# Cross-attention with a quantised FFN: the seams behind attention and behind up are reordered

### What does this kernel compute?

```python
# x: 8 x 128 x 512, context: 8 x 128 x 512, 32 heads over 4 kv groups, head size 128
x = x + attention(layernorm(x), context) @ Wo        # keys and values from context and normalised x

def act_qdq(x):                                      # over the WHOLE tensor, 16 bits
    mn, mx = minimum(min(x), 0), maximum(max(x), 0)
    scale = maximum((mx - mn) / 65535, 1e-12)
    zp = clip(round(-mn / scale), 0, 65535)
    return (clip(round(x / scale) + zp, 0, 65535) - zp) * scale

# wg, wu, wd: weights quantised to 4 bits in blocks of 32 (512 -> 1376 -> 512)
xq   = act_qdq(layernorm(x))
up   = act_qdq(xq @ wu.T);  gate = act_qdq(xq @ wg.T)
gate = act_qdq(gate * fixed_qdq(sigmoid(gate)))
o    = act_qdq(gate * up)
x    = x + o @ wd.T
```

### What does the change do?

In the last attention steps TensorE transposes the normalised tiles (X2_AT), and ScalarE copies them, at the end of a step and not before the projection; VectorE applies the second layer norm at the start of the odd steps and takes the extremes of y at the steps of EXT_AT. The last batch's extremes go ahead of its normalisation. Between attention and gate the two columns of partition extremes are turned into one partition, so one reduction and one matmul spread them, without the product with the identity. VectorE, no longer ScalarE, forms the high parts of xq; chunk 0 of the first tokens is rounded, split and multiplied in halves. Behind up the last tile is made and evacuated in two halves, all gate products are rounded before up, the first product comes in halves, eleven minimum reductions become three behind all products, the first three pieces of oq get their high part at once, and the counts of warm matmuls go from 12, 12, 16 to 15, 14, 10.

```diff
-P_FIRST = 8
+LOWEST = ((0, 4), (4, 8), (8, FT))
+XQ_PIECES = [(0, 0, 256), (0, 256, 512)] + [(c, 0, 512) for c in range(1, HC)] + [(c, 512, 1024) for c in range(HC)]
+EXT_AT = {51: 0, 53: 1, 55: 2, 57: 3, 61: 4, 62: 5, 63: 6}
@@ TensorE, attention steps @@
-                for b in X2_AT.get(t, ()):
-                    transpose_x2(b)
                 if t >= 1:
                     project(t - 1)
...
                 head_out(t)
                 if f < STEPS:
                     q_second(f)
+                for b in X2_AT.get(t, ()):
+                    transpose_x2(b)
             project(STEPS - 1)
-            keep_warm(12)
+            keep_warm(15)
+
+            pe.wait_ge(worst_out, 1)
+            nc.tensor.transpose(banks[SC][0:1, 0:P], worst[:, 0:1], ident[:, :])
+            nc.tensor.transpose(banks[SC][0:1, P:2 * P], worst[:, 1:2], ident[:, :]).then_inc(x_turned, 1)
+            pe.wait_ge(ones_set, 1)
+            pe.wait_ge(x_top, 1)
+            nc.tensor.matmul(banks[SC + 1][:, 0:2], ones[0:1, :], x_worst[0:1, 0:2], start=True, stop=True).then_inc(x_spread, 1)
             transpose_x2(B - 1)
-
-            pe.wait_ge(worst_out, 1)
-            nc.tensor.transpose(banks[SC][0:2, 0:P], worst[:, :], ident[:, :]).then_inc(x_turned, 1)
-            pe.wait_ge(ones_set, 1)
-            pe.wait_ge(x_diag, 1)
-            nc.tensor.matmul(banks[SC + 1][:, 0:2], ones[0:2, :], x_worst[0:2, 1:3], start=True, stop=True).then_inc(x_spread, 1)
-            keep_warm(12)
+            keep_warm(14)
@@ TensorE, gate and up @@
-            for c in range(HC):
-                pe.wait_ge(xq_lo, c + 1)
+            for half in range(2):
+                pe.wait_ge(xq_lo, half + 1)
+                for t in range(3):
+                    for n, (i, j) in enumerate(((0, 0), (0, 1), (1, 0))):
+                        nc.tensor.matmul(banks[t][:, half * 256:half * 256 + 256], wgu[:, t, i, 0:P],
+                                         xq[:, j, 0, half * 256:half * 256 + 256], start=half == 0 and n == 0, stop=False)
+            for c in range(1, HC):
+                pe.wait_ge(xq_lo, c + 2)
...
+                if n < 2 * FT - 1:
+                    for c in range(HC):
+                        mm = ffn_part(1, n // FT, n % FT, c, UP_BANK(n))
+                    mm.then_inc(u_mm, 1)
+            for half in range(2):
+                pe.wait_ge(u_free, 2 * FT + half - 8)
                 for c in range(HC):
-                    mm = ffn_part(1, n // FT, n % FT, c, UP_BANK(n))
+                    for n, (i, j) in enumerate(((0, 0), (0, 1), (1, 0))):
+                        mm = nc.tensor.matmul(banks[UP_BANK(2 * FT - 1 + half)][:, 0:256],
+                                              wgu[:, 2 * FT - 1, i, c * P:(c + 1) * P],
+                                              xq[:, j, c, 512 + half * 256:768 + half * 256],
+                                              start=c == 0 and n == 0, stop=c == HC - 1 and n == 2)
                 mm.then_inc(u_mm, 1)
-            pe.wait_ge(u_free, 2 * FT)
+            pe.wait_ge(u_free, 2 * FT + 1)
             pe.wait_ge(worst_out, 5)
-            keep_warm(16)
+            keep_warm(10)
@@ ScalarE @@
-                for b in X2_AT.get(t, ()):
-                    copy_x2(b)
                 act.wait_ge(pv_mm, t + 1)
...
                 if f < STEPS:
                     q_upper(f)
+                for b in X2_AT.get(t, ()):
+                    copy_x2(b)
             copy_x2(B - 1)
...
-            for i in range(2 * HC):
-                c, th = i % HC, i // HC
-                rounded(x2t_i[:, c, th * 512:(th + 1) * 512], x2t[:, c, th * 512:(th + 1) * 512], QX).then_inc(xq_round, 1)
-                if i >= 1:
-                    xq_half(i - 1)
-            xq_half(2 * HC - 1)
+            for c, first, end in XQ_PIECES:
+                rounded(x2t_i[:, c, first:end], x2t[:, c, first:end], QX).then_inc(xq_round, 1)
...
-            for t in range(P_FIRST):
+            for t in range(FT):
                 p_rounded(t)
             act.wait_ge(q_inv, 4)
-            for t in range(FT):
+            rounded(up_i[:, 0, 0:512], up[:, 0, 0:512], QU).then_inc(u_round, 1)
+            rounded(up_i[:, 0, 512:TOK], up[:, 0, 512:TOK], QU).then_inc(u_round, 1)
+            for t in range(1, FT):
                 rounded(up_i[:, t, :], up[:, t, :], QU).then_inc(u_round, 1)
-                if t + P_FIRST < FT:
-                    p_rounded(t + P_FIRST)
...
-                if i >= 1:
+                if i < 3:
+                    oq_half(i)
+                elif i >= 4:
                     oq_half(i - 1)
@@ VectorE @@
-                if b == B - 1:
-                    y_extremes(b)
...
-                if b < B - 1:
-                    y_extremes(b)
-
+            def ln2_extremes(b):
+                y_extremes(b)
+                dve.wait_ge(ln2_rstd, b + 1)
                 dve.wait_ge(y_ext_out, b + 1)
                 nc.vector.tensor_scalar(stats[:, QX, :, b], y_ext[:, b, :], mv[:, b, 0:1], rstd[:, b:b + 1],
...
                 if t + 1 < STEPS:
                     p_lower(t + 1)
+                if final and t % QUADS >= 3 and t % 2 == 1:
+                    ln2_apply(t % QUADS // 2 - 1)
...
-                if final and t % QUADS >= 2 and t % 2 == 0:
-                    ln2_apply(t % QUADS // 2 - 1)
+                if t in EXT_AT:
+                    ln2_extremes(EXT_AT[t])
             nc.vector.memset(ones, 1.0).then_inc(ones_set, 1)
             add_y(STEPS - 1)
             ln2_stats(B - 1)
-            ln2_apply(B - 1)
+            ln2_extremes(B - 1)
...
             worst_of(QX, B)
+            ln2_apply(B - 1)
             dve.wait_ge(x_turned, 1)
-            nc.vector.tensor_reduce(x_worst[0:2, 0:1], banks[SC][0:2, 0:P], AX.X, ALU.max).then_inc(x_top, 1)
-            dve.wait_ge(x_top, 1)
-            nc.vector.tensor_scalar(x_worst[0:2, 1:3], ident[0:2, 0:2], x_worst[0:2, 0:1], None, ALU.mult).then_inc(x_diag, 1)
+            nc.vector.tensor_reduce(x_worst[0:1, 0:2], banks[SC][0:1, 0:2 * P].rearrange("p (n k) -> p n k", n=2),
+                                    AX.X, ALU.max).then_inc(x_top, 1)
...
-            for i in range(2 * HC):
-                c, cols = i % HC, slice((i // HC) * 512, (i // HC) * 512 + 512)
+            for i, (c, first, end) in enumerate(XQ_PIECES):
+                dve.wait_ge(xq_round, i + 1)
+                nc.vector.tensor_scalar(xq[:, 0, c, first:end], x2t_i[:, c, first:end], 0.5, None, ALU.mult).then_inc(xq_hi, 1)
                 dve.wait_ge(xq_hi, i + 1)
-                lo(xq[:, 1, c, cols], x2t_i[:, c, cols], xq[:, 0, c, cols], 0.5).then_inc(xq_lo, 1)
+                lo(xq[:, 1, c, first:end], x2t_i[:, c, first:end], xq[:, 0, c, first:end], 0.5).then_inc(xq_lo, 1)
...
-            for n in range(FT + 1, 2 * FT):
+            for n in range(FT + 1, 2 * FT - 1):
                 evacuate(up, QU, n, UP_BANK(n), u_mm, u_free)
+            evacuate_half(0)
+            evacuate_half(1)
...
-            product(0)
-            for t in range(FT):
-                if t + 1 < FT:
-                    product(t + 1)
-                dve.wait_ge(o_prod, t + 1)
-                nc.vector.tensor_reduce(stats[:, QO, 1, t:t + 1], up[:, t, :], AX.X, ALU.min, negate=True).then_inc(o_stat, 1)
+            dve.wait_ge(p_round, FT)
+            product(0, 0, 512, FT, 1)
+            product(0, 512, TOK, 0, 2).then_inc(o_prod, 1)
+            for t in range(1, FT):
+                product(t, 0, TOK, t, t + 2).then_inc(o_prod, 1)
+            for k, (first, end) in enumerate(LOWEST):
+                dve.wait_ge(o_prod, end)
+                nc.vector.tensor_reduce(stats[:, QO, 1, k:k + 1], up[:, first:end, :], AX.XY, ALU.min, negate=True).then_inc(o_stat, 1)
```

More of the change, by code:

```diff
@@ L205, in build @@
         ones_set = sem("ones_set")
-        x_turned, x_top, x_diag, x_spread = (sem(n) for n in ("x_turned", "x_top", "x_diag", "x_spread"))
+        x_turned, x_top, x_spread = (sem(n) for n in ("x_turned", "x_top", "x_spread"))
         worst_out, worst_red, q_inv, dve_chain = (sem(n) for n in ("worst_out", "worst_red", "q_inv", "dve_chain"))
@@ L534, in _ @@
             for c in range(HC):
-                pe.wait_ge(xq_lo, HC + c + 1)
+                pe.wait_ge(xq_lo, HC + c + 2)
                 mm = ffn_part(0, 1, 0, c, 0)
@@ L1017, in _, with evacuate_half @@
             chain(nc.vector.tensor_scalar(qc[:, QX, 9:10], qc[:, QX, 3:4], 2.0 / W_SCALE, None, ALU.mult))
-            for i in range(2 * HC):
-                c, cols = i % HC, slice((i // HC) * 512, (i // HC) * 512 + 512)
+            for i, (c, first, end) in enumerate(XQ_PIECES):
+                dve.wait_ge(xq_round, i + 1)
+                nc.vector.tensor_scalar(xq[:, 0, c, first:end], x2t_i[:, c, first:end], 0.5, None, ALU.mult).then_inc(xq_hi, 1)
                 dve.wait_ge(xq_hi, i + 1)
-                lo(xq[:, 1, c, cols], x2t_i[:, c, cols], xq[:, 0, c, cols], 0.5).then_inc(xq_lo, 1)
```

(28 more changed lines are left out.)

### What did one profiled run look like?

The page is one execution under the profiler, slowest core; times in us unless marked ns, Lnnn a source line. Parts: engine busy times, 40 slices in busy tenths (PEclk is TensorE's granted clock), DMA queues, the critical chain, the costliest instruction groups (busy, mean ns, idle before and its releaser), DMA issues.

```text
span 833.5 us, 12648 instructions
## 1 busy us (share of the span) xinstructions
PE 782.4 (94%) x4782; PEld 469.3 (56%) x4782; DVE 601.2 (72%) x1111; ACT 436.1 (52%) x946; POOL 231.0 (28%) x366
## 2 busy tenths in 40 slices
PE   8999999999999999999999999998779999931998
PEld 3456576666666666666666666664434444410445
DVE  5876557788777788777788778998646559979431
ACT  6255446656656656656656655545541029763910
POOL 0210313456434456434456434433200000000000
PEclk9999999999999999999999999999999999975999
DMA  9224046756456656466756447987561000000011
GB/s 317 74 78 126 21 92 142 166 130 149 102 118 149 164 130 150 101 117 149 165 130 149 102 92 163 171 157 146 108 116 23 1 0 1 1 1 0 26 39 39
DMA packets 203581, 85.51 MB, mean 103 GB/s; under 512 B 170368, under 2 KB 187008, under 8 KB 203520
## 3 DMA queue, kind: packets, MB, share of 16 engines
q1 hardware_dynamic: 203520, 84.69, 44.3%
HBM read 31.72 MB, written 10.75 MB: 51 GB/s over the span
## 4 chain that ended last, share of the span: by engine, by line
PE 79%; DVE 9%; POOL 3%; DMA 3%; issue 2%; ACT 2%; SPq 1%; ACTq 0%; POOLq 0%; DVEq 0%
PE bank L326 23%; PE bank L510 14%; PE bank L444 12%; PE bank L428 9%; PE bank L416 8%; PE bank L563 7%; PE bank L448 6%; POOL arena L1129 2%; DMA arena<-in_x 2%; DVE arena L757 2%; DVE arena L1088 1%; DMA arena<-in_w_units 1%; ACT arena L613 1%; DVE nraw L812 1%; ACT arena L689 1%
## 5 line engine op out<-in xcount | busy, mean ns | idle before, releaser
L326 PE MATMUL bank<-arena 128*128 128x256 f16 (+1 forms) x1872 | 260.6, 292 | 1.9 <-DVE arena L757 1.9
L326 PEld LDWEIGHTS bank<-arena 128*128 128x128 f16 x1872 | 183.0, 98 | 83.3 <-DVE arena L757 3.4
L1129 POOL TENSOR_SCALAR arena<-arena,rsum 128x256 f32<-128x256 f32 x256 | 134.2, 524 | 304.9 <-DVE rsum L823 290.8
L757 DVE SCALAR_TENSOR_TENSOR arena<-bank,arena 128x512 f16<-128x512 f32 x168 | 114.7, 689 | 112.4 <-ACT arena L571 111.9
L757 DVE SCALAR_TENSOR_TENSOR arena<-arena 128x512 f16<-128x512 f32 (+5 forms) x196 | 170.7, 885 | 25.8 <-ACT arena L571 25.3
L571 ACT ACTIVATE arena<-bank 128x512 f16<-128x512 f32 x168 | 98.7, 598 | 165.1 <-PE bank L428 94.1
L571 ACT ACTIVATE arena<-arena 128x512 f16<-128x512 f32 (+6 forms) x172 | 135.3, 809 | 44.8 <-POOL arena L1129 19.4
L613 ACT ACTIVATE arena<-bank,nmax 128x256 f32<-128x256 f32 x256 | 117.8, 472 | 56.6 <-DVE nmax L815 55.1
L444 PE MATMUL bank<-arena 128*128 128x512 f16 x512 | 122.5, 382 | 1.8 <-ACT arena L571 1.8
L510 PE MATMUL bank<-arena 128*128 128x512 f16 x528 | 115.8, 383 | 2.1 <-DVE arena L757 2.1
L428 PE MATMUL bank<-arena 128*128 128x512 f16 x384 | 93.3, 379 | 2.6 <-DMA arena<-arena 2.6
(11 more groups left out here) (93 smaller groups left out, 487.0 us busy)
## 6 DMA issues: line engine op xcount, KB each, us to landing
arena<-in_w_units SPq DMA_DIRECT2D x33, 256.0 KB, 3.6
w_ready<-arena SPq DMA_DIRECT2D x33, 256.0 KB, 3.3
arena<-in_wq SPq DMA_DIRECT2D x32, 256.0 KB, 3.6
arena<-in_wo SPq DMA_DIRECT2D x32, 256.0 KB, 3.6
arena<-in_x SPq DMA_DIRECT2D x1, 2048.0 KB, 15.0
out<-arena SPq DMA_DIRECT2D x7, 256.0 KB, 2.0
arena<-in_wk SPq DMA_DIRECT2D x4, 256.0 KB, 4.8
arena<-in_ctx_t SPq DMA_DIRECT2D x4, 256.0 KB, 5.1
```

Of the source, the lines that this page charges most:

```text
L326: last = nc.tensor.matmul(bank, a(i, c), b(j, c), start=start and c == 0 and n == 0, stop=stop and c == chunks - 1 and n == 2)
L757: return nc.vector.scalar_tensor_tensor(out=dst, in0=src, scalar=scale, in1=part, op0=ALU.mult, op1=ALU.subtract)
L1129: done = nc.gpsimd.tensor_scalar(p_s[:, t % 2, :, hh, :], p_s[:, t % 2, :, hh, :], rsum[:, t % 2, hh:hh + 1], P_SCALE, ALU.mult, ALU.mult)
```

### How fast was the old version?

| | |
|---|---|
| time, median of 3 | 834.17 us (833.83 to 835.82) |
| the profiled execution: time, span | 835.34 us, 833.5 us |
| PE busy | 782.4 us (94%) |
| DVE busy | 601.2 us (72%) |
| ACT busy | 436.1 us (52%) |
| mean granted TensorE clock | 0.977 |

### What was predicted before the run?

TensorE was taken as the bound nearly everywhere, the change acting in three places where it waits: 4.5 + 2.0 + 3.7 = 10.2 us off 834.2, so 824.0 us, range 821.0 to 828.0 us.

### Did it help?

Change in run time: -1.3%.

The changed kernel takes 823.30 us (median of 4, 822.81 to 823.92) against 834.14 us (median of 4, 833.83 to 835.82): 10.8 us less, ratio 0.9867, 95% interval 0.9855 to 0.9878. The profiled execution took 823.92 us with a span of 822.1 us, against 835.34 and 833.5 us.

What follows compares the result with a forecast made beforehand.

Steps and rivals of the forecast that it cites:

- Attention: Last attention steps: earlier project(61), no clock fall and no 1.87 us wait sum to about 5 us, 4.5 counted.
- an earlier start of project(61): Last attention steps: with transposes and copies behind the projection, extremes off even steps, project(61) starts 2.5 us earlier.
- no fall of the clock: Last attention steps: no clock falls, 1.2 us gained; before, project(61)'s eight matmuls ran at the lower clock.
- no wait for the last tile: Last attention steps: TensorE's 1.87 us idle time for the last normalised tile goes.
- Attention to gate: Gate could start 1.4 us earlier without the 2.08 us idle time; fifth tile waits near 0.9; 2.0 us gain counted.
- VectorE's high parts: Before gate: VectorE forms both parts, about 1.2 us per chunk; late evacuations make the fifth gate tile wait near 0.9 us.
- its 0.6 for the quantiser: Attention to gate: single-partition extremes and the late ln2_apply bring the quantiser about 0.6 us forward.
- Behind up: Between up and down: half evacuation, fewer reductions with a half first tile, and shorter warm-up together gain 3.7 us.
- The half evacuation: Behind up: a half as last evacuation saves 0.6 us.
- Half a first tile and three reductions for eleven: Behind up: with these, the reductions end about 1.7 us earlier.
- The shorter warm-up: Before down: ten warm matmuls instead of sixteen take about 4.3 of 5.70 us, gaining 1.4 us.
- The strongest rival of the forecast: Gate and down each some 5 us more at 1.2 GHz, attention gives nothing back: about 837 us; slower given 0.02.

### Why was the prediction right?

The forecast was 824.0 us, 10.2 us less; 823.3 was measured, with 10.8 us less, and the span shrank by 11.4. Direction and range held, and each of the three places gave time, but the terms came close partly by errors that cancel. The main cause is the end of attention: 5.7 of the 11.4 us lie ahead of the last addition to y, and with the order of the attention steps alone put back the kernel took 830.35 us, 7.0 more. Term by term:

- **Attention, 4.5 us counted, 5.72 measured.** The three parts of the forecast (an earlier start of project(61), 2.5 us; no fall of the clock, 1.2; no wait for the last tile, 1.87) add up to 5.6 us; it called them about 5 and counted 4.5 without a reason. That 5.6 is near the 5.72 is luck, for two parts were wrong in opposite directions. project(61) starts 6.3 us earlier (595.27 to 589.00), because VectorE's maxima of step 63 come 5.6 us earlier (590.05 to 584.45): 2.8 us had been won by the start of head_out(60) already (583.59 to 580.77), and the normalisation and extremes of y that stood ahead of the maxima, 2.9 us with the wait for them, are gone from there. VectorE's order alone gained 3.0 us to the last addition, the order of TensorE and ScalarE alone 2.3; each leaves the other's stall, and together they are worth 5.7. The step that failed on the other side is that no clock would fall: head_out(63) waits 2.19 us for the transposed probabilities, whose DMA landed 6.00 us after their low part, and its six matmuls take 2.74 us for 1.46. From project(62) to project(63) 3.6 of 9.4 us are lost again. About 1.2 us of that loss is the clock, and it is not there in every execution: with 4 warm matmuls for 14 in front of gate, which changes nothing before that point, the wait was 2.04 us, the clock held and the last addition came at 603.80 instead of 605.00.
- **Attention to gate, 2.0 us counted, 2.87 measured.** The start of gate after the last addition moved by 1.63 us (forecast 1.4). The extremes in one partition and the last batch's order gave 0.31 of the 0.6 expected (last addition to the spread extremes: 5.39 to 5.08 us). VectorE's high parts were priced at 1.2 us for each chunk and a wait of 0.9 us of the fifth tile; a chunk took 1.06 us and the wait was 0.24. From the spread extremes to the first gate matmul it takes 3.41 us and not 4.73. The remaining 1.2 us is, net of that wait, the low-clock stretch that gate had before and no longer has: granted 0.70 and 0.73 from 621 to 627 us, by an estimate from these two values 1.7 us lost. The forecast had no price for it. The parts that it names, 1.4 earlier and 0.9 of waiting, leave 0.5 us (1.1 if its 0.6 for the quantiser is not within the 1.4); the rest of its 2.0 has no row behind it, and that the clock filled the gap is luck. With ScalarE forming the high parts again, the fifth tile started 1.48 us later and the kernel took 825.02 us, so the move to VectorE, which the forecast priced mainly as a cost, was worth 1.5 to 1.7 us. No run put back the extremes in one partition or the halves of chunk 0 alone.
- **Behind up, 3.7 us counted, 2.9 measured.** The half evacuation gave 0.51 us (forecast 0.6). Half a first tile and three reductions for eleven gave 1.33 (forecast 1.7): the products start 0.98 us after the first rounding begins and not 1.37 (0.39 us gained), and reductions and products together take 0.94 us less. The shorter warm-up gave 1.28 us at the start of down, less 0.27 us that down took longer since it began before the clock had risen (granted 0.58 from 760 to 763 us). With sixteen warm matmuls put back, the start of down moved by 1.70 us, 1.4 net. The half evacuation and the merged reductions are read from the landmarks; no run put them back alone.

The strongest rival of the forecast, a clock left low at gate and down, did not occur at gate (granted 1.00 from 606 to 627 us) and cost 0.27 us at down. Its other half, that attention gives nothing back because the transposed probabilities come no earlier, did not occur either: they came about 3.8 us earlier. But they were the right thing to look at, for the projections ahead of them gained 9.4 us, and the difference is the 2.19 us wait. The rival's 837 us has no sum: 834.2 less 5.7 for the other two terms, with 5 or 10 us lost to the clock, is 833.5 or 838.5.

Why the clock holds at gate now is not settled. It was not the longer row of warm matmuls: with 4 of them for 14 the clock held as well and the kernel took 822.99 us, the same. What differs is the idle time ahead of gate, 0 or 1.95 us against 2.08 before, but the length of one idle time does not decide it: in the kernel with 4 warm matmuls the clock also held behind 2.00 and 2.04 us. The Trainium skill (TensorE: Matmul & The Clock Gate, What's actually happening) says that the gate looks at activity on a beat of its own that the kernel's start does not reset, so that the moment of a change varies with the phase. The traces agree as far as they go: the sixteen warm matmuls in front of down took 5.70 us in one run and 6.12 in another, and the same wait in front of head_out(63) ended with the clock low in one trace (2.19 us) and high in another (2.04 us).

### What carries over to other kernels?

When an in-order engine waits inside a step, look at two queues: the one with the early consumer (transposes ahead of a projection) and the one with the late producer (reductions ahead of the maxima). Mending one leaves the stall at the other: here each order alone brought about half (2.3 and 3.0 of 5.7 us). After both, ask which transfer has lost its slack, and price it from its landing time in the profile and not from its duration at the issuing queue. Where ScalarE rounds and splits and VectorE waits, the split may be cheaper on VectorE even if that engine has the evacuations to do: here a whole piece took VectorE 1.06 us and the two operations took ScalarE 1.22. And compare several executions before a microsecond that hangs on the clock is put down to an edit.

### What did the runs show of the hardware?

- The same transposition of probabilities by DMA landed 6.0 us after issue in the changed kernel and 4.2 us in the kernel before; over the earlier steps of the changed kernel (300 to 560 us) the median is 4.3 us. In the four traces of kernels with both attention orders changed, the transposition of step 63 took 5.9 or 6.0 us. Its data moved for about 2.8 us in both; in the changed kernel about 2 us passed between the last data and the landing, before about 0.3. Why is open. The 1.7 to 3.5 us of the issuing queue's rows are not its latency.
- Stretches at the lower clock level (1.2 GHz) followed TensorE's idle times of 1.99, 2.05, 2.08, 2.19, 2.20, 3.00, 3.20 and 3.92 us in these traces, and none followed 1.87, 1.90, 1.93, 1.95, 2.00 and 2.04 us. The clock fell behind 1.99 us in one trace and held behind 2.04 us in another, so the length alone does not decide. The Trainium skill (TensorE: Matmul & The Clock Gate, Why this matters for your kernels) tolerates longer gaps between bursts than those of about 2 us that the clock did not survive here; the measurement decides.
- The eleven reductions of 128x1024 took 1.21 us each by their own duration but 1.13 us from start to start, so three of up to 128x4096 (12.00 us in all) save only 0.5 us over eleven (12.5 us by start to start). The Trainium skill (VectorE: DVE Perf Modes, The TRN2 errata) gives an instruction that reads SBUF a fixed cost beside its elements; its formula for an f32 addition, elements plus 151 cycles at 0.96 GHz, gives 1.22 us for 1024, near the 1.21 us measured. The trace shows the next instruction starting 0.08 us before the end of each, so by an estimate from that formula (151 cycles are 0.16 us) about half of the fixed cost overlaps the neighbour and is not won back by merging.
